# A matmul without a reader behind sixteen early maxima of a softmax attention, 8 cores

### What does this kernel compute?

```python
scores = jnp.einsum('btkgd,bskd->bkgts', qg, k) * scale     # 16 heads of 16, 4 key/value heads
scores = scores + jnp.tril(jnp.ones((T, T)))[None, None, None]   # 1 is added, nothing is masked out
p = jax.nn.softmax(scores, axis=-1)
out = jnp.einsum('bkgts,bskd->btkgd', p, v).reshape(B, T, C)
return out @ wo.T + bo
```

### What does the change do?

Behind each early maximum with a number above 8 that has no entry in `late`, TensorE multiplies the 128x128 identity by a 128x512 tile of projected queries into bank 0. Nothing reads the product; bank 0 is written anew by the first scores of the loop. These are 16 matmuls, behind numbers 20, 21, 26 and 31 to 43, and they wait for no semaphore.

```diff
                 for a in range(AHEAD):
                     maxima(a)
                     turn_max(a)
                     for job in late.get(a, ()):
                         job()
+                    if a > 8 and a not in late:
+                        pe.matmul(PS[:, 0, :], C["identb"][:, :], PP[:, 0, 0, :], start=True, stop=True)
                 pe.wait_ge(constant_rows["k"], 32)
```

### Where does the old version spend its time?

One profiled execution on the slowest core, in us unless ns is written; L12 is line 12 of the kernel. 1 busy time (PEld: TensorE's weight loads), 2 busy tenths in 40 slices (PEclk: granted clock), 3 DMA queues, 4 the chain that ended last, 5 costly groups with the idle time before them and its releaser, 6 DMA issues. The chain is left out here.

```text
span 693.2 us, 9519 instructions; the slowest of 8 cores (688.6 to 693.2 us)
## 1 busy us (share of the span) xinstructions
PE 571.4 (82%) x3446; PEld 258.6 (37%) x3446; DVE 469.9 (68%) x907; ACT 351.3 (51%) x532; POOL 154.4 (22%) x174
## 2 busy tenths in 40 slices
PE   0188888879999999999997859989698839979956
PEld 0044445543312222222232334545455534433335
DVE  3178997758688989898945157999855771571224
ACT  2346562324136777677776433543355604477724
POOL 1014765440000000000005000475035550000003
PEclk9679999989559999999998879999999957999978
DMA  8920000000000000000000000000000000000000
GB/s 235 298 66 1 0 1 1 0 24 10 9 8 1 1 2 1 2 2 2 0 1 1 0 1 1 1 1 0 1 2 1 0 0 1 0 17 1 1 1 17
DMA packets 7315, 12.38 MB, mean 18 GB/s; under 512 B 2740, under 2 KB 5364, under 8 KB 7012
## 3 DMA queue, kind: packets, MB, share of 16 engines
q1 hardware_dynamic: 6740, 11.24, 5.4%
q10 hardware_dynamic: 528, 0.52, 0.3%
HBM read 11.43 MB, written 0.26 MB: 17 GB/s over the span
## 5 line engine op out<-in xcount | busy, mean ns | idle before, releaser
L1502 DVE TENSOR_REDUCE maxima<-banks 128x1 f32<-128x512 f32 x256 | 160.3, 684 | 23.5 <-PE banks L1319 22.6
L1475 ACT ACTIVATE pt<-banks 128x1024 f32<-128x1024 f32 x128 | 126.2, 1023 | 47.0 <-PE banks L1353 27.5
L1319 PE MATMUL banks<-k_stack,q_stack 48*128 48x512 f16 x256 | 90.3, 415 | 5.7 <-DVE q_stack L1274 0.9
L605 PE MATMUL banks<-x_high,w 128*128 128x512 f16 x208 | 82.5, 397 | 3.3 <-DVE moe_s L690 3.3
L605 PE MATMUL banks<-x_low,w 128*128 128x512 f16 x208 | 82.1, 395 | 0.0
L1364 PE MATMUL banks<-pt,v_aug 128*32 128x512 f32 x512 | 69.9, 619 | 1.1 <-ACT pt L1475 0.6
L1344 PE MATMUL banks<-q_stack,k_stack 58*128 58x512 f16 x256 | 68.8, 397 | 0.5 <-ACT pt L1475 0.4
L627 PE MATMUL banks<-w,moe_h_halves 128*128 128x256 bf16 x416 | 55.2, 277 | 15.7 <-DVE moe_h_halves L695 12.6
L672 ACT ACTIVATE moe_s<-banks 128x512 f32<-128x512 f32 x52 | 30.7, 594 | 49.0 <-PE banks L605 49.0
L1319 PEld LDWEIGHTS banks<-k_stack,q_stack 48*128 48x128 f16 x256 | 19.8, 95 | 93.9 <-DVE maxima L1502 69.4
L627 PEld LDWEIGHTS banks<-w,moe_h_halves 128*128 128x128 f16 x416 | 39.2, 99 | 36.2 <-DVE moe_h_halves L695 21.7
(11 more groups left out here) (314 smaller groups left out, 908.5 us busy)
## 6 DMA issues: line engine op xcount, KB each, us to landing
w<-in_w SPq DMA_DIRECT2D x3, 832.0 KB, 10.1
w_gate_up<-in_w_gate_up SPq DMA_DIRECT2D x1, 2048.0 KB, 16.3
w_proj<-in_w_proj SPq DMA_DIRECT2D x1, 1024.0 KB, 18.3
x<-in_x ACTq DMA_DIRECT2D x1, 512.0 KB, 8.6
x<-in_x SPq DMA_DIRECT2D x1, 512.0 KB, 8.1
wqk<-in_wqk SPq DMA_DIRECT2D x1, 512.0 KB, 14.4
copies<-in_copies SPq DMA_DIRECT2D x1, 512.0 KB, 5.5
stacks<-in_stacks SPq DMA_DIRECT2D x1, 512.0 KB, 5.7
```

What stands on the lines that cost most here:

```text
L605: mm = pe.matmul(PS[:, bank, :], w[:, d, cols], src[:, d, n * CH:(n + 1) * CH], start=(d == 0 and q == 0), stop=(d == 1 and q == 1))
L1319: pe.matmul(take("max", a), QS[rows, p, j * P:(j + 1) * P], KS[rows, (p // 2) % NKV, half * CH:(half + 1) * CH], start=True, stop=True).th ...
L1475: act.activation(PT[:, r % 2, heads, :], PS[:, heads, :], ACT.Exp).then_inc(exp_done, 1)
L1502: dve.tensor_reduce(M[:, p, cols_at(TPC * e + j, 1), half], PS[:, RING["max", a][0], :], X_AX, ALU.max).then_inc(max_done, 1)
```

### What were the times without the change?

| | us |
|---|---|
| median of 3 runs | 694.57 (692.7 to 694.61) |
| the profiled execution | 695.05 |
| its slowest core's span (core 1) | 693.2 (cores: 688.6 to 693.2) |
| TensorE busy in the span | 571.4 (82%) |
| VectorE busy in the span | 469.9 (68%) |
| 256 reductions of maxima, line 1502 | 160.3, mean 684 ns |
| 256 matmuls of maxima, line 1319 | 90.3, mean 415 ns |
| granted TensorE clock, mean of core 1 | 0.905 |

### What did the forecast say?

The prediction took TensorE, at a granted clock of 0.50, to become the bound: 4.9 us behind maxima 31 to 43 and about 1 us behind 20, 21 and 26, written as about +5.5 us, 700.0 us, between 693.5 and 702.5.

### What happened to the run time?

New time over old: 1.0117, so slower.

| | before | after |
|---|---|---|
| ratio, after over before | | 1.0117 (95% interval 1.0087 to 1.0148) |
| median | 694.57 us (3 runs) | 703.65 us (20 runs) |
| cores' spans in the profiled execution | 688.6 to 693.2 us | 694.2 to 699.4 us on six cores |

The kernel is slower by 1.17%, 8.1 us of 694.57. In some executions of either kernel the cores of one die are some per cent longer; the ratio leaves those out, the median of 703.65 us does not, and of the profiled execution after, where cores 2 and 3 took 709 us so, core 7 (698.6 us) is read here.

What follows compares the result with a forecast made beforehand.

Steps and rivals of the forecast that it cites:

- VectorE was taken as the bound: Behind maxima 31 to 43: VectorE's reductions run without a gap, 0.626 us each; TensorE has only half a slot left.
- A slot was put at 1.01 us: Behind maxima 31 to 43: maximum plus new matmul takes 1.01 us against 0.626, so the first score comes 4.9 us later.
- The three matmuls behind 20, 21 and 26: Early stage, TensorE already the bound or nearly so: three matmuls at 0.50 us, less a little slack, add about 1 us.
- The sum: Whole kernel: the delays of the thirteen and the three matmuls together were given as about +5.5 us, 700.0 us.
- No later wait: Loop behind the early stage: it starts later by the whole delay, and no later wait absorbs any of it.
- The clock was to stay down: Behind maxima 31 to 43: clock stays at 0.50; full clock would save at most 3.5 us in the loop's first 7 us.
- The strongest way to the other side: Clock rises about 5 us into the thirteen, about 3 us return in the loop: 694.6 us; same was given 0.28.

### Why the prediction missed

The prediction was 700.0 us, slower, within 693.5 to 702.5; measured were a median of 703.65 us and a ratio of 1.0117, which on 694.57 us is 702.7, a little above the range. The direction held, and so did the mechanism for thirteen of the sixteen new matmuls. The size was too small, +5.5 us forecast and +8.1 measured, and for the other three a part of the mechanism was missing.

The main cause: TensorE runs the early stage at a granted clock of 0.50 and becomes the bound, because each new matmul takes all rows of the array for 0.54 us. First maximum to first score grew from 39.5 to 48.2 us. With sixteen new matmuls of as many columns on 48 rows, in the half of the array that a maximum leaves free, the ratio was 1.0004; with the clock held at 1.00 by eight more full ones, it was 0.9902, and a slot, a maximum with its new matmul, took 0.64 us instead of 1.08.

- VectorE was taken as the bound behind maxima 31 to 43, with no room for the new matmul. This held. VectorE's busy time in that stretch went from 6.40 of 6.50 us to 9.20 of 14.80.
- A slot was put at 1.01 us, which gave thirteen times 0.38, or 4.9 us. This was too small by as much as the next term, 1.4 us: it took 1.08 us a slot and 6.3 us in all. The price of a matmul was taken as a third of a slot with one maximum and two stack matmuls. In that slot the 0.11 us of a change between 48 and 128 rows falls twice on three matmuls; with a new matmul behind each maximum it falls on every matmul. The stretch had also taken a little less than thirteen reductions before, 7.96 us, since TensorE starts it ahead of VectorE by the banks of the ring, and a short transpose in it (203.62 to 203.82 us of core 7) now adds 0.20.
- The three matmuls behind 20, 21 and 26 were put at about 1 us. This is the step that failed: they added 2.4 us (1.30 for the first two, 1.08 for the third). It left out that maxima without other work between them had run two at a time in the two halves of the array; the lines marked x3 in 1.03 us and x2 in 0.61 us showed it before. A matmul on all 128 rows costs its own 0.54 us and that overlap. With these three taken out the ratio was 1.0070, so they carry 2 to 3 of the 8 us.
- The sum was written as 5.5 us, but its terms, 4.9 and about 1, make 5.9. The slip is 0.4 us of the 2.6 that were missing.
- No later wait was to absorb the delay. Nearly: 0.9 us came back at the loop's end and 0.9 behind it, where dips of the clock were shorter or gone. Why was not tried.
- The clock was to stay down. This held in the profiled execution, on all eight cores: 0.50 from the slots with values to 8 to 9 us into the loop, with TensorE busy for 14.80 of 14.80 us in the thirteen. The Trainium skill (TensorE: Matmul & The Clock Gate, Part 1) says that activity releases the throttle; by that rule the stretch would have come up to full clock on its way, and this trace does not agree. There was luck in this step: it took the stretch of the stacks as a sign that such density does not bring the clock up, and with only the new matmuls behind 31 to 43 in the kernel, the clock rose in just that stretch on three cores of eight.

The strongest way to the other side, a rise of the clock within the thirteen, did not come. Keeping the clock from falling did pay: with eight more matmuls among the values, where it falls, the kernel took 686.77 us beside 694.02.

### What carries over to other kernels?

A filler matmul is free only where its engine has time left at the clock that it has there, not at full clock: take start to start of equal instructions from that stretch, and count what a change between matmuls on few rows and on all adds (0.11 us each time here). With fillers from the point where the clock falls onward it stayed up here, and the kernel gained 6.8 us; with those behind that point alone the slow stretch grew longer, and it lost 8.1. And look whether neighbouring matmuls on few rows run at once (x2 in the time of one): a full matmul between them costs that overlap too.

### What did the hardware show that was not expected?

In the kernel after, TensorE was busy by the profile for all of 27.8 us on core 7, from 182.0 to 209.8, nearly all of it with matmuls of 512 columns, and stayed at 0.50. At 1.00 a mix of a maximum, four short value matmuls and one new matmul, 1.12 us a slot, left the clock up on all eight cores; without the new matmul, 0.905 us a slot, it fell on all eight. One program then showed both levels on different cores at once: with only the new matmuls behind 31 to 43, three cores were at 1.00 from about 187 us on and five at 0.50 beyond 200 us, and their spans lay 9 to 14 us apart.
